# A decoder layer on eight cores: down weights staged in the self keys' buffer, low parts made at other times, the query projection behind the maxima, and another order of the cross attention

**Profiler page.** The page is one execution under the profiler, slowest core; times in us unless marked ns, Lnnn a source line. Parts: engine busy times, 40 slices in busy tenths (PEclk is TensorE's granted clock), DMA queues, the critical chain, the costliest instruction groups (busy, mean ns, idle before and its releaser), DMA issues.

```text
span 162.6 us, 3651 instructions; the slowest of 8 cores (158.2 to 162.6 us)
## 1 busy us (share of the span) xinstructions
PE 122.1 (75%) x1212; PEld 100.6 (62%) x1212; DVE 99.9 (61%) x203; ACT 69.5 (43%) x112; POOL 52.9 (33%) x62
## 2 busy tenths in 40 slices
PE   1999996979968943323852499758899999999940
PEld 1677764446766642323741386637799999999930
DVE  0419968914366888887997628765455573367552
ACT  1278696080728847730212962324712321524100
POOL 6136506061496742124690000011013340362311
PEclk9999997555999998555555559999999999999996
DMA  4994400693000157400000000000000000001001
GB/s 108 205 304 176 129 4 4 200 302 147 4 4 0 30 198 212 147 0 0 4 0 4 0 4 2 4 6 4 0 4 0 0 4 0 0 4 34 32 0 67
DMA packets 4449, 9.54 MB, mean 59 GB/s; under 512 B 1138, under 2 KB 2290, under 8 KB 4163
## 3 DMA queue, kind: packets, MB, share of 16 engines
q1 hardware_dynamic: 4208, 9.13, 18.4%
q10 hardware_dynamic: 191, 0.18, 0.6%
q0 software_dynamic: 32, 0.01, 0.0%
HBM read 8.18 MB, written 1.08 MB: 57 GB/s over the span
## 4 chain that ended last, share of the span: by engine, by line
PE 52%; DVE 19%; issue 13%; ACT 10%; DMA 1%; DVEq 1%; POOLq 0%; ACTq 0%; POOL 0%
DVE maxima L856 5%; PE max_scores L1115 5%; PE max_scores L1116 4%; PE max_scores L1117 4%; PE chain L1115 3%; PE chain L1132 3%; PE pv L1248 3%; PE chain L1117 3%; PE chain L1116 3%; ACT q_rows L618 3%; PE scores L1143 2%; PE max_scores L1199 2%; PE chain L1122 2%; DVE stream L897 2%; DVE stream L922 2%
## 5 line engine op out<-in xcount | busy, mean ns | idle before, releaser
L524 POOL TENSOR_TENSOR rstd<-rstd,minus_half 128x1 f32<-128x1 f32 x12 | 6.8, 564 | 56.1 <-DVE rstd L911 56.1
L856 DVE TENSOR_REDUCE maxima<-max_scores 128x8 f32<-128x512 f32 x23 | 15.1, 686 | 10.8 <-PE max_scores L1199 10.7
L648 ACT ACTIVATE probs<-scores 128x512 f32<-128x512 f32 x24 | 13.8, 594 | 14.0 <-PE scores L1229 13.5
L1248 PE MATMUL pv<-values,probs 128*64 128x64 f32 x384 | 16.9, 247 | 3.2 <-ACT probs L648 3.2
L1248 PEld LDWEIGHTS pv<-values,probs 128*64 128x64 f32 x384 | 15.5, 159 | 4.8 <-issue 4.5
L530 POOL TENSOR_TENSOR attn_w_then_hidden<-s_k,attn_w_then_hidden 128x512 fp32r<-128x512 f32 x7 | 9.0, 1292 | 15.3 <-ACT attn_w_then_hidden L689 15.3
L1199 PE MATMUL max_scores<-x_k,q 96*128 96x64 f16 x128 | 7.6, 221 | 6.1 <-DVE q L848 4.0
L1199 PEld LDWEIGHTS max_scores<-x_k,q 96*128 96x128 f16 x128 | 6.4, 117 | 7.8 <-issue 7.4
L689 ACT ACTIVATE attn_w_then_hidden<-s_k 128x512 fp32r<-128x512 f32 x8 | 5.1, 633 | 13.0 <-DVE s_k L944 13.0
L1229 PE MATMUL scores<-q,x_k 97*64 97x256 f16 x64 | 7.1, 322 | 3.1 <-DMA q<-maxima_t 2.8
L922 DVE TENSOR_SCALAR stream<-stream,mean_var,rstd 128x256 f32<-128x256 f32 x12 | 8.1, 684 | 1.9 <-POOL rstd L524 1.9
(11 more groups left out here) (185 smaller groups left out, 370.1 us busy)
## 6 DMA issues: line engine op xcount, KB each, us to landing
probs<-in_late_w SPq DMA_DIRECT2D x2, 512.0 KB, 7.2
q<-in_f_wg SPq DMA_DIRECT2D x1, 1024.0 KB, 8.1
q<-in_f_wu SPq DMA_DIRECT2D x1, 1024.0 KB, 10.7
probs<-in_f_wd SPq DMA_DIRECT2D x2, 512.0 KB, 5.2
x_k<-in_x_T SPq DMA_DIRECT2D x2, 256.0 KB, 5.5
stream<-in_x_tok SPq DMA_DIRECT2D x1, 512.0 KB, 10.0
cos_sin<-cos_sin_table SPq DMA_DIRECT2D x1, 512.0 KB, 4.2
k_split_parts<-k SPq DMA_DIRECT2D x4, 128.0 KB
```

Of the source, the lines that this page charges most:

```text
L648: nc.scalar.activation(PT[pr][:, bass.ts(x, 512)], psX[k % 2][:], ACT.Exp).then_inc(L.exp, 1)
L856: nc.vector.tensor_reduce(mx[t][:, bass.ts(m, 8)], max_banks(L, t)[m % len(max_banks(L, t))][:].rearrange("p (c k) -> p c k", k=SEQ), AX_X ...
L1248: last = nc.tensor.matmul(psO[pr][(h % 2) * SEQ:(h % 2 + 1) * SEQ, col:col + VW], PT[pr][:, bass.ts(h, SEQ)], vb(L, t)[:, pr, h * L.VS:h * ...
```

**Old kernel.**

| what | value |
|---|---|
| measured time, median of 3 | 163.11 us (163.09 to 164.81) |
| profiled execution: its time, span of the slowest core | 164.15 us, 162.6 us |
| busy: TensorE, VectorE, ScalarE, GpSimd | 122.1, 99.9, 69.5, 52.9 us |
| 61 to 82 us: TensorE busy, granted clock | 9.49 us, 0.57 |
| 82 to 89 us | 1.96 us, 0.50 |
| 89 to 106 us | 12.98 us, 0.73 |
| 106 to 117 us | 8.16 us, 1.00 |
| 117 to 134 us, 134 to 155 us | 16.86 us, 21.00 us, both 1.00 |
| VectorE busy in 61 to 82 us | 17.58 us |
| GpSimd's subtraction for the first half of f_wd_lo | starts at 72.77 us, 2.34 us |

**Reference program.**

```python
# x (64, 64, 256), ctx (64, 64, 128), pos (64, 64, 2)
x = layernorm(x + self_attention(x))      # 16 heads of 16, causal, ALiBi, biases
x = layernorm(x + cross_attention(x, ctx)) # 32 heads of 8; axial rotary on q and k by pos
x = layernorm(x + (silu(x @ Wg.T) * (x @ Wu.T)) @ Wd.T)   # hidden 1024

# both attentions:
scores = q @ k.T * scale                  # self: + causal mask - slope * |i - j|
out = softmax(scores) @ v
out = out @ Wo (+ bias)
```

**Modification.** The raw down weights are loaded into the self keys' buffer instead, after the last self score, and both transfers stand behind the moves of the rotated keys. Both low parts of the up weights move from VectorE to GpSimd, behind the self attention's last normalisation, and GpSimd makes those of the down weights only after the query spread of both tiles. Half of the high row copies of each tile move from ScalarE to VectorE. `project(1, 0)` stands behind `transpose_maxima(C, 0)`. The lists of VectorE, ScalarE and TensorE have another order in the cross attention, and the last two down products end half 0 before half 1.

```diff
-    wd_raw = [cut(late[i], 0, HID // P // 2, E) for i in range(2)]
+    wd_raw = [cut(K3[S][:, i], 0, HID // P // 2, E) for i in range(2)]
...
         def load_ffn_down(i):
-            if i == 0:
-                sw.wait(sp, "wo")
-                cw.wait(sp, "wk", "wv")
-            else:
-                cw.wait(sp, "wq", "wo")
+            sp.wait_ge(S.xscore, NT * S.STEPS)
...
-        load_ffn_down(0)
         load_rows(C, 0, 1)
         move_rows(C, 1, 1)
+        load_ffn_down(0)
         load_ffn_down(1)
...
# gpsimd
-        pool.wait_ge(C.spread[1], len(C.spreads(1)))
+        pool.wait_ge(S.new, NT * NP)
+        fw.split_low(pool, nc.gpsimd, "wu", 0)
+        fw.split_low(pool, nc.gpsimd, "wu", 1)
+        out_bias(C, 1)
+        by_cos(3)
+        pool.wait_ge(C.spread[1], NT * len(C.spreads(1)))
         fw.split_low(pool, nc.gpsimd, "wd0")
         fw.split_low(pool, nc.gpsimd, "wd1")
-        out_bias(C, 1)
-        by_cos(3)
...
# scalar: rows_high
-            for i in range(QUADS):
+            for i in range(QUADS // 2):
...
# scalar: order
-        fw.split_high(act, "wu", 0)
-        fw.split_high(act, "wu", 1)
         probs(S, 1, 0)
...
         place_v(1)
-        fw.split_high(act, "wd0")
         attn_high(S, 1, 1)
         rot_high(2)
         rows_high(0)
         spread_q(C, 0)
+        fw.split_high(act, "wu", 0)
+        fw.split_high(act, "wu", 1)
         input_high(S, 1)
+        fw.split_high(act, "wd0")
         fw.split_high(act, "wd1")
         plain(3)
+        probs(C, 0, 0)
+        probs(C, 0, 1)
+        probs(C, 0, 2)
         rot_high(3)
         rows_high(1)
-        probs(C, 0, 0)
-        probs(C, 0, 1)
-        spread_q(C, 1)
-        probs(C, 0, 2)
         probs(C, 0, 3)
         probs(C, 0, 4)
+        spread_q(C, 1)
         probs(C, 0, 5)
         probs(C, 0, 6)
+        attn_high(C, 0, 0)
         probs(C, 0, 7)
-        attn_high(C, 0, 0)
...
# vector: rows_low becomes rows_dve
+            for i in range(QUADS // 2, QUADS):
+                nc.vector.tensor_copy(two_groups(rows(C, t, 0), 0, i),
+                                      part16[0][t][quad(i), 0].rearrange("r c n -> r (c n)")).then_inc(C.rhi, 1)
...
# vector: order
         rot_low(0)
+        input_low(S, 0)
         swapped(1)
         by_sin(1)
-        input_low(S, 0)
         rotated(1)
...
         rot_low(1)
+        swapped(2)
         attn_low(S, 1, 0)
-        swapped(2)
...
         input_low(S, 1)
-        fw.split_low(dve, nc.vector, "wu", 0)
         maxima(C, 0, 2)
         maxima(C, 0, 3)
-        fw.split_low(dve, nc.vector, "wu", 1)
         maxima(C, 0, 4)
...
         maxima(C, 0, 7)
+        shifts(C, 0)
         swapped(3)
-        shifts(C, 0)
         by_sin(3)
...
         maxima(C, 1, 0)
+        normalise(C, 0, 0)
         maxima(C, 1, 1)
         maxima(C, 1, 2)
         maxima(C, 1, 3)
+        attn_low(C, 0, 0)
         maxima(C, 1, 4)
         maxima(C, 1, 5)
+        add_residual(C, 0, 0)
         maxima(C, 1, 6)
         maxima(C, 1, 7)
-        normalise(C, 0, 0)
+        normalise(C, 0, 1)
         shifts(C, 1)
-        attn_low(C, 0, 0)
-        normalise(C, 0, 1)
-        add_residual(C, 0, 0)
...
# tensor
         max_scores(C, 0, 3)
-        project(1, 0)
         max_scores(C, 0, 4)
...
         transpose_maxima(C, 0)
+        project(1, 0)
         scores(C, 0, 0)
...
         scores(C, 0, 3)
+        attend(C, 0, 2)
         scores(C, 0, 4)
-        attend(C, 0, 2)
         attend(C, 0, 3)
+        scores(C, 0, 5)
+        attend(C, 0, 4)
+        scores(C, 0, 6)
         max_scores(C, 1, 0)
         max_scores(C, 1, 1)
-        attend(C, 0, 4)
+        attend(C, 0, 5)
         max_scores(C, 1, 2)
+        transpose_attn(C, 0, 0)
         max_scores(C, 1, 3)
-        scores(C, 0, 5)
+        scores(C, 0, 7)
         max_scores(C, 1, 4)
-        scores(C, 0, 6)
+        attend(C, 0, 6)
         max_scores(C, 1, 5)
+        project_out(C, 0, 0)
         max_scores(C, 1, 6)
+        attend(C, 0, 7)
         max_scores(C, 1, 7)
-        attend(C, 0, 5)
-        attend(C, 0, 6)
-        scores(C, 0, 7)
-        transpose_attn(C, 0, 0)
+        transpose_attn(C, 0, 1)
         transpose_maxima(C, 1)
-        attend(C, 0, 7)
-        project_out(C, 0, 0)
-        transpose_attn(C, 0, 1)
...
         down(1, 1)
-        down(1, 2)
+        down(1, 2, [0])
         down(1, 3, [0])
+        down(1, 2, [1])
         down(1, 3, [1])
```

More of the change, by code:

```diff
@@ L646, in probs @@
             if L is C and t == 0 and x == L.NX // 2:
-                fw.wait(act, f"wd{pr}")
+                if pr == 0:
+                    sw.wait(act, "wo")
+                    cw.wait(act, "wk", "wv")
+                else:
+                    cw.wait(act, "wq", "wo")
             nc.scalar.activation(PT[pr][:, bass.ts(x, 512)], psX[k % 2][:], ACT.Exp).then_inc(L.exp, 1)
@@ L676, in gate_tanh @@
             if n == 0:
-                act.wait_ge(S.xscore, NT * S.STEPS)
+                fw.wait(act, "wd0", "wd1")
             if n > 1:
@@ L830, in rot_low, with rows_dve @@
                                     ALU.subtract).then_inc(C.lo[o], 1)
-        def rows_low(t):
+        def rows_dve(t):
             dve.wait_ge(C.lo[0], t + 1)
@@ L891, in add_residual @@
             if L is F:
-                dve.wait_ge(f_down, NP * JOBS * (t + 1) - (NP - 1 - pr if t == NT - 1 else 0))
+                dve.wait_ge(f_down, NP * JOBS * (t + 1) - (2 * (NP - 1 - pr) if t == NT - 1 else 0))
             else:
@@ L1023, in _ @@
         rot_low(2)
-        rows_low(0)
+        rows_dve(0)
         third_copy(dve, nc.vector, C, 0, 0)
@@ L1046, in _ @@
         rot_low(3)
-        rows_low(1)
+        rows_dve(1)
         third_copy(dve, nc.vector, C, 1, 0)
```

**Predicted.** Mid-kernel, a chain through VectorE, ScalarE and one small transfer bounds; from 117 us TensorE is full. 163.1 - 0.7 (earlier feed-forward start) - 0.7 (shorter tail) = 161.7 us, range 159.6 to 163.6 us.

**After the run.** Slower: a run takes 2.2% more time than it did.

| kernel | median | lowest to highest | ratio to the kernel before, 95% interval |
|---|---|---|---|
| before | 163.41 us | 163.09 to 164.81 | |
| changed | 167.23 us | 167.16 to 167.44 | 1.0221 (1.0144 to 1.0298) |

The change made the kernel slower, by 3.8 us between the medians. Executions in which the cores of one die ran longer, at a lower granted clock, count in the medians and are left out of the ratios and intervals. The profiled execution of the changed kernel spans 165.7 us on its slowest core, against 162.6 us.

What follows compares the result with a forecast made beforehand.

Steps and rivals of the forecast that it cites:

- The two normalisations lose their stall: On VectorE before the first cross scores: 2.88 us for work of 0.41 us each, so about 2 us removed.
- bring the first cross scores forward by some 4.5 us: First tile's cross attention: shorter VectorE work and the moved query projection start these scores near 84.5 us.
- The term for the early part: Before the first tile's query spread: about 1 us lost, as six row copies and not four stand ahead.
- The second tile's query spread ends near 95 us: Last rotation begins near 85.5 us, its spread ends near 95 us; second tile's maxima start near 96, not 98.28 us.
- The second tile's shift row stays near 105.4 us: Cross attention: about 2 us of VectorE work put between 5.39 us of maxima cancels their earlier start.
- the gain of 0.5 to 0.8 us: Start of the feed-forward part: earlier by this much because the first tile's output is further on.
- The way to slower: Second tile's maxima: TensorE, idle near 92 to 95 us, stays at half clock; about 165 us, slower by over 1% 0.10.
- VectorE's closing chain starts 0.7 us earlier: Tail: the first half's last product ends one block of six matmuls earlier, 0.7 us, and the closing chain with it.

**Why the prediction was wrong.**

The forecast was 161.7 us, 1.4 us faster than 163.1 us; the kernel took 167.23 us against 163.41 us.

**The main cause.** The change leaves TensorE idle in the two waits that the second tile's chain has (for the query spread, 2.78 us, and for the shift row, 2.81 us with 1.92 us shortly before), and behind each its granted clock falls to 0.50 (1.2 GHz) instead of 1.00 (2.4 GHz) while its products are on the critical chain. The number that shows it: with 29 meaningless matmuls put into those waits and nothing else changed, the clock stayed at 1.00 and the kernel took 163.81 us, 3.4 us less than the changed one and 1.0016 times (0.9979 to 1.0052) the kernel before. Filling only the first wait gave 165.98 us, filling only those around the shift row 165.51 us. From the second tile's first maximum to its fifth cross scores the kernel before took 14.65 us, the changed one 19.19 us, and the changed one with the waits filled 15.49 us: the clock is 3.7 us of that loss, the new order by itself 0.8 us.

The two waits have different origins. In the kernel before TensorE was late with the first tile's scores and attends, and busy for 3.83 of the 4 us from 93 to 97 us. The change starts these scores 2.7 us earlier and ends the query spread 2.0 us later, and the wait opens between them; with the order of the cross attention put back it was still there, 3.61 us long. The wait for the shift row the new order empties: an attend, an output projection and a transpose used to stand in it, and now stand ahead of it.

The Trainium skill, "TensorE: Matmul & The Clock Gate", Part 1, section "What's actually happening", says it in one sentence: "the default state is throttled, and activity releases the throttle." The traces agree: 1.00 behind the filled waits, 0.50 behind the empty ones.

Point by point:

- *The two normalisations lose their stall of about 2 us.* Right: they took 2.88 us, up to 75.57 us, beside a subtraction of GpSimd that ended at 75.11 us, and 0.73 us once that was moved. The Trainium skill, "SBUF — State Buffer", section "Who interferes with whom", describes an exclusive lock on a port pair that GpSimd and some instructions of VectorE contend for, where the loser "fully blocks"; the 2.88 us against 0.73 us agree with it.
- *VectorE without the low parts of the up weights, and the projection in the wait for the shift row, bring the first cross scores forward by some 4.5 us.* Right in kind, too large: 2.7 us (88.83 to 86.09 us). What was removed was sized right: from the first maximum to the clamp of the shift row the first tile took 9.1 us instead of 14.2 us. The term for the early part was mis-sized. I took 1 us, it was 2.3 us: the attention's low part, now behind a swap, came 1.1 us later (60.74 to 61.85 us), the six projection products after it ran at the lower clock (0.41 us each against 0.28 us), and the row copies took 1.83 us instead of 1.23 us.
- *The second tile's query spread ends near 95 us, and its maxima start near 96 us.* It ended at 96.69 us, and they started at 97.73 us. The third rotation's swap began at 87.06 us instead of 85.39 us, since the moved projection, twelve products at half clock, ended only near 86 us. Its start was late by the same early part.
- *The second tile's shift row stays near 105.4 us.* This is the step that failed: it was clamped at 108.77 us, and the gain of 0.5 to 0.8 us that the forecast took at the start of the feed-forward part became a loss of 3.6 us (118.04 to 121.60 us). I had added VectorE's inserted work, about 2 us, to 5.39 us of maxima, and put the price of TensorE's clock at nothing. The inserted work was sized right: with the clock at 1.00 the stretch from the first maximum to the clamp took 8.93 us against 7.09 us, 1.8 us more. At the lower clock it took 11.04 us, 2.1 us on top, and the cross scores and the projection behind it lost 1.6 us more.
- *The way to slower: TensorE stays at half clock through the second tile's maxima, about 165 us.* The mechanism was named, but slower by over 1% got a chance of only 0.10, and only one of its two stretches was priced. The clock did not stay at its lower level, it rose near 91 us and fell back behind the wait for the spread. And it fell a second time around the wait for the shift row: the work that used to fill it was moved ahead, which I had counted as a gain ("the first tile's output is further on") without asking what TensorE would then do in that wait.
- *VectorE's closing chain starts 0.7 us earlier, and the tail ends as much earlier.* The start is right: from the first gate product to the first residual of the tail pass 36.82 us (121.60 to 158.42 us) instead of 37.55 us (118.04 to 155.59 us). Not all of it reached the end: from the first gate product to the end of the span pass 44.1 us instead of 44.6 us on the slowest cores, and 44.3 us instead of 44.5 us in the mean of all eight.

The new order of the cross attention is enough for the loss: put alone into the kernel before, it gave 167.05 us, part of it the order's own delay ahead of the clamp (8.98 us against 7.09 us) and part the lower clock behind the emptied wait for the shift row. Putting the early part of the change back (a low part, a swap and the first tile's row copies where they had been) made the first tile's maxima 2.95 us earlier and the kernel not clearly faster (166.35 to 167.68 us). With the order put back instead, the executions ranged from 166.69 to 173.12 us, and that time decides nothing. What stays open is the time that a kernel would take with the order put back and a busy TensorE in the wait for the spread; it was not tried.

**What to carry to other kernels.**

Work of TensorE that seems to delay a stage may be what keeps its clock up through the next wait; before moving it ahead of a wait, write down what TensorE does in that wait and at which granted clock the products behind it run. Where the windows show a busy share that falls and a clock of 0.50 right behind it, a few overwritten matmuls put into the wait are a cheap test: if the kernel gets faster by adding work, the clock is the cause. Price a reordering at both clock levels, since a gain early in a chain can be lost whole at the lower one.

**What the runs showed that was not expected.**

- Adding work made the kernel faster: 29 matmuls of about 0.23 us each (12 took 2.76 us) brought it from 167.23 to 163.81 us.
- The two filled waits were not independent in the traces. Filling the first alone made the idle time before the shift row longer and the lower clock behind it last up to 115 us, so the stretch from the clamp to the fifth cross scores grew from 8.15 to 9.11 us.
- The clock had stood at 1.00 from 93 to 97 us in the changed kernel although TensorE was busy for only 1.38 us of these 4; the fall showed in the windows behind, 0.71 and then 0.50, when it was busy again. The lower clock is paid by the work that follows a wait.
- The kernel before is itself near such a fall. In its profiled execution the clock was at 0.50 behind the second shift row on two of the eight cores: on core 3 from 106 to 112 us, where the stretch from the clamp to the fifth cross scores took 10.3 us, against 7.56 us on the slowest core.
